# Seven TensorE transposes of a fused layer become DMA transposes on SyncE's queue

### What does this kernel compute?

```
xn = _layernorm(x, axis=-1)
x = x + _L0_attn_ref(xn, ...) + _L0_ffn_ref(xn, ...)

def _act_quant(x):
    scale = 127.0 / jnp.clip(jnp.max(jnp.abs(x), axis=-1, keepdims=True), 1e-05)
    xq = jnp.clip(jnp.round(x * scale), -128.0, 127.0) / scale
gate = jax.nn.silu(_bitlinear(x, w_gate))
up = _bitlinear(x, w_up)
return _bitlinear(gate * up, w_down)
```

### What does the change do?

The 56 block transposes per tile leave TensorE. SyncE issues instead five DMA transposes per tile from SBUF to SBUF: the normalised row, the quantised row and the heads (each 128x1024 bf16, 256 KB), and the quantised product in two halves (each 128x2048 bf16, 512 KB). A DMA moves bf16 and not half of a float, so ScalarE first subtracts the rounding constant in SBUF and writes bf16 (`decode_xq`, `decode_h`). VectorE no longer copies the turned heads out of PSUM. `down` waits for the halves of the product, the first gate group for the quantised row, the projection for the normalised row, and VectorE's `turn_queries` for the heads. The stores of y are issued one pass later in SyncE's order, and one rotary buffer goes.

```diff
-            for t in range(NT + 1):
+            def turn_xn(t):
+                e.wait_ge(Vxn2, t + 1)
+                if t:
+                    e.wait_ge(Tv, t)
+                e.dma_start_transpose(out=blocks(xn2T[:]), in_=xn2b[:]).then_inc(LdXn, 16)
+            def turn_xq(t):
+                e.wait_ge(Sxq, t + 1)
+                if t >= 2:
+                    e.wait_ge(Tu, 8 * (t - 1))
+                e.dma_start_transpose(out=blocks(xqT[t % 2][:]), in_=xq_b[:]).then_inc(LdXq[t % 2], 16)
+            def turn_q(t):
+                e.wait_ge(Sqk, t + 1)
+                if t:
+                    e.wait_ge(Vrot, t)
+                e.dma_start_transpose(out=blocks(qkraw[:]), in_=qk2[:]).then_inc(LdQ, 16)
+            def turn_h(t, half):
+                part = slice(half * 2048, (half + 1) * 2048)
+                e.wait_ge(Shq, 4 * t + 2 * half + 2)
+                if t:
+                    e.wait_ge(Tout, t)
+                e.dma_start_transpose(out=blocks(hqT[:, part]), in_=hq_b[:, part]).then_inc(LdH[half], 16)
+            for t in range(NT + 2):
+                if t < NT:
+                    turn_q(t)
                 if t + 2 < NT:
-                    e.wait_ge(Txq, t + 1)
+                    e.wait_ge(Sxq, t + 1)
                     e.dma_start(out=xb[t % 2][:], in_=x_in[rows(t + 2), :]).then_inc(LdX[t % 2], 16)
+                if t >= 2:
+                    tp = t - 2
                     e.wait_ge(Vy, tp + 1)
                     e.dma_start(out=y_out[rows(tp), :], in_=xr[tp % 2][:]).then_inc(StY[tp % 2], 16)
+                if t + 1 < NT:
+                    turn_xn(t + 1)
+                if 1 <= t <= NT:
+                    turn_h(t - 1, 0)
+                    turn_h(t - 1, 1)
+                if t + 1 < NT:
+                    turn_xq(t + 1)
+                if 2 <= t < NT:
+                    e.wait_ge(StY[t % 2], 16 * (t // 2))
+                    e.dma_start(out=xr[t % 2][:], in_=x_in[rows(t), :]).then_inc(LdR[t % 2], 16)
...
             def down(t, lo, hi):
+                    if m == 16:
+                        e.wait_ge(LdH[1], 16 * (t + 1))
                     if m == 0:
-                        e.wait_ge(Sh, 8 * t + 8)
+                        e.wait_ge(LdH[0], 16 * (t + 1))
...
                 for n in range(8):
-                    if tp >= 0:
-                        turn_h(tp, n)
                     if t < NT:
                         gate(t, n)
-                        if n == 0:
-                            turn_q(t)
-                        if n == 3 and t + 1 < NT:
-                            turn_xn(t + 1)
-                        if n == 6 and t + 1 < NT:
-                            turn_xq(t + 1)
...
+            def decode_xq(t):
+                e.wait_ge(Vxm, t + 1)
+                if t:
+                    e.wait_ge(LdXq[(t - 1) % 2], 16 * ((t - 1) // 2 + 1))
+                e.activation(out=xq_b[:], in_=xb[t % 2][:], func=AF.Identity,
+                             bias=decode[:], scale=1.0).then_inc(Sxq, 1)
+            def decode_h(t, i):
+                part = slice(i * 1024, (i + 1) * 1024)
+                e.wait_ge(Vhq, 2 * t + i // 2 + 1)
+                if t and i % 2 == 0:
+                    e.wait_ge(LdH[i // 2], 16 * t)
+                e.activation(out=hq_b[:, part], in_=h_sb[:, part], func=AF.Identity,
+                             bias=decode[:], scale=1.0).then_inc(Shq, 1)
...
-                    if tp >= 0:
-                        move_h(tp, n)
+                    if tp >= 0 and n < 4:
+                        decode_h(tp, n)
...
-                        if n == 3 and t + 1 < NT:
-                            move_xn(t + 1)
-                        if n == 6 and t + 1 < NT:
-                            move_xq(t + 1)
+                        if n == 5 and t + 1 < NT:
+                            decode_xq(t + 1)
...
             def turn_queries(t):
-                e.wait_ge(Vq, t + 1)
+                e.wait_ge(LdQ, 16 * (t + 1))
...
             def product(t, n):
+                if t:
+                    e.wait_ge(Shq, 4 * (t - 1) + n // 2 + 1)
```

More of the change, by code:

```diff
@@ L14 @@
 F8 = mybir.dt.float8e4
-I16 = mybir.dt.int16
 AF = mybir.ActivationFunctionType
@@ L20 @@
 MAGIC = 12582912.0
-CODE = 16384.0
 NEGM = -3.0e38
@@ L137, in build_nc @@
         xn2T = sb("xn2T", [128, D], BF16)
+        xq_b = sb("xq_b", [128, D], BF16)
         xqT = [sb(f"xqT{i}", [128, D], BF16) for i in range(2)]
@@ L140, in build_nc @@
         qkraw = sb("qkraw", [128, 1024], BF16)
-        rtv = [sb(f"rtv{i}", [64, 1024], BF16) for i in range(2)]
+        rtv = sb("rtv", [64, 1024], BF16)
         krot = [sb(f"krot{i}", [128, 1024], BF16) for i in range(3)]
@@ L150, in build_nc @@
         h_sb = sb("h_sb", [128, DI], F32)
+        hq_b = sb("hq_b", [128, DI], BF16)
         hqT = sb("hqT", [128, DI], BF16)
@@ L162, in bank, with blocks @@
             return pF[:, (i % 4) * 512:(i % 4 + 1) * 512]
-        def low_half(buf):
-            return buf[:].bitcast(BF16).rearrange("p (n two) -> p n two", two=2)
+        def blocks(ap):
+            return ap.rearrange("p (c n) -> p c n", n=128)
         def by_head(ap):
@@ L188, in build_nc @@
         Vst = S("Vst"); Sln0 = S("Sln0"); Sln = S("Sln"); Vxn2 = S("Vxn2"); Vxm = S("Vxm")
-        Txn = S("Txn"); Sxn = S("Sxn"); Txq = S("Txq"); Sxq = S("Sxq")
+        Sxq = S("Sxq")
+        LdXn = S("LdXn")
+        LdXq = [S(f"LdXq{i}") for i in range(2)]
         Tg = S("Tg"); Tu = S("Tu"); Ss = S("Ss"); Vp = S("Vp"); Vhq = S("Vhq")
-        Th = S("Th"); Sh = S("Sh")
+        Shq = S("Shq")
+        LdH = [S(f"LdH{i}") for i in range(2)]
         Tqk = S("Tqk"); Tv = S("Tv"); Sqk = S("Sqk"); Sv = S("Sv")
-        Tq = S("Tq"); Vq = S("Vq"); Vrot = S("Vrot")
+        LdQ = S("LdQ"); Vrot = S("Vrot")
         Tsim = S("Tsim"); Vmax = S("Vmax"); Sx = S("Sx"); Te = S("Te"); Se = S("Se")
@@ L263, in sync_engine @@
+            turn_xn(0)
+            turn_xq(0)
+            for t in range(NT + 2):
+                if t < NT:
+                    turn_q(t)
                 if t + 2 < NT:
-                    e.wait_ge(Txq, t + 1)
+                    e.wait_ge(Sxq, t + 1)
                     e.dma_start(out=xb[t % 2][:], in_=x_in[rows(t + 2), :]).then_inc(LdX[t % 2], 16)
-                if t >= 1:
-                    tp = t - 1
+                if t >= 2:
+                    tp = t - 2
                     e.wait_ge(Vy, tp + 1)
@@ L307, in next_bank @@
                 return pT[b]
[L309 to L326, removed]
-                if n == 0:
[L328 to L343, removed]
             def project(t, half):
                 if half == 0:
-                    e.wait_ge(Sxn, t + 1)
+                    e.wait_ge(LdXn, 16 * (t + 1))
                     if t:
@@ L361, in gate @@
                 if n == 0:
-                    e.wait_ge(Sxq, t + 1)
+                    e.wait_ge(LdXq[t % 2], 16 * (t // 2 + 1))
+                    if t == 1:
+                        e.wait_ge(Ss, 8)
                 elif n == 1 and t >= 2:
@@ L374, in up @@
                     e.wait_ge(Vp, 8 * t + n - 1)
+                elif n == 0 and t == 1:
+                    e.wait_ge(Vp, 8)
                 for k in range(8):
@@ L460, in tensor_engine @@
             e.wait_ge(Vbe, 1)
-            turn_xn(0)
             project(0, 0)
             project(0, 1)
-            turn_xq(0)
             shares = [0, 7, 14, 21, 28, 34, 40, 46, 52, 58, 64]
@@ L516, in next_bank @@
                 return pT[(turn - 1) % 2]
[L518 to L526, removed]
-                             bias=decode[:], scale=1.0).then_inc(Sxq, 1)
[L529 to L533, removed]
+            def decode_xq(t):
[3 more added lines that the diff above has]
+                e.activation(out=xq_b[:], in_=xb[t % 2][:], func=AF.Identity,
+                             bias=decode[:], scale=1.0).then_inc(Sxq, 1)
+            def decode_h(t, i):
[5 more added lines that the diff above has]
+                             bias=decode[:], scale=1.0).then_inc(Shq, 1)
             def move_qk(t):
                 e.wait_ge(Tqk, t + 1)
+                if t:
+                    e.wait_ge(LdQ, 16 * t)
                 src = by_head(pS[0][:])
@@ L574, in scalar_engine @@
             norm_scale(1)
-            move_xn(0)
+            decode_xq(0)
             move_qk(0)
             move_v(0)
-            move_xq(0)
             for t in range(NT + 1):
@@ L581, in scalar_engine @@
                 for n in range(8):
-                    if tp >= 0:
-                        move_h(tp, n)
+                    if tp >= 0 and n < 4:
+                        decode_h(tp, n)
                     if t < NT:
-                        if n == 0:
-                            next_bank()
                         if 8 * t + n >= 2:
@@ L622, in settle @@
                 e.wait_ge(Vc, n_chain)
-            chained(e.memset(decode[:], -CODE))
```

(15 more changed lines are left out.)

### Where does the old version spend its time?

The page is one execution under the profiler, slowest core; times in us unless marked ns, Lnnn a source line. Parts: engine busy times, 40 slices in busy tenths (PEclk is TensorE's granted clock), DMA queues, the critical chain, the costliest instruction groups (busy, mean ns, idle before and its releaser), DMA issues.

```text
span 3917.9 us, 67339 instructions; the slowest of 8 cores (3886.0 to 3917.9 us)
## 1 busy us (share of the span) xinstructions
PE 3572.7 (91%) x23274; PEld 1852.5 (47%) x23340; DVE 2281.6 (58%) x3965; ACT 1654.7 (42%) x2753; POOL 0.2 (0%) x4
## 2 busy tenths in 40 slices
PE   1004999999999999999999999999999999999998
PEld 0002555555555555555555555555555555555454
DVE  5997655555555655565555655556555655556453
ACT  0001444444444444444444444444444444444343
POOL 0000000000000000000000000000000000000000
PEclk6557999999999999999999999999999999999889
DMA  7772000000000000000000000000000000000000
GB/s 239 248 244 75 17 33 33 32 18 33 33 33 17 33 33 33 30 20 33 33 33 22 29 33 33 33 17 33 33 33 23 28 33 33 33 17 33 33 12 23
DMA packets 39978, 180.72 MB, mean 46 GB/s; under 512 B 5091, under 2 KB 5092, under 8 KB 36836
## 3 DMA queue, kind: packets, MB, share of 16 engines
q1 hardware_dynamic: 39652, 176.41, 13.2%
HBM read 142.85 MB, written 33.55 MB: 45 GB/s over the span
## 4 chain that ended last, share of the span: by engine, by line
PE 91%; DVE 5%; issue 2%; DMA 2%; ACT 0%; SPq 0%; DVEq 0%; ACTq 0%
PE pF L376 23%; PE pF L440 23%; PE pF L368 23%; PE pS L354 6%; PE pF L455 3%; PE pT L333 3%; PE pT L409 2%; PE pS L393 2%; DVE stage L661 1%; DVE stage L664 1%; DVE wsums L643 1%; DMA stage<-wgT 1%; PE pF L423 1%; PE pS L356 1%; PE pT L313 1%
## 5 line engine op out<-in xcount | busy, mean ns | idle before, releaser
L440 PE MATMUL pF<-wd,hqT 128*128 128x512 fp8e4 x4096 | 995.9, 381 | 0.7 <-ACT hqT L532 0.7
L368 PE MATMUL pF<-wg,xqT 128*128 128x512 fp8e4 x4096 | 976.4, 382 | 1.4 <-ACT xqT L526 1.4
L376 PE MATMUL pF<-wu,xqT 128*128 128x512 fp8e4 x4096 | 976.4, 382 | 0.0
L761 DVE SCALAR_TENSOR_TENSOR h_sb<-pF,xst,gsb 128x512 f32<-128x512 f32 x512 | 384.4, 751 | 588.4 <-PE pF L376 588.3
L376 PEld LDWEIGHTS pF<-wu,xqT 128*128 128x128 bf16 x4096 | 392.3, 98 | 429.4 <-issue 23.2
L532 ACT ACTIVATE hqT<-pT,decode 128x512 bf16<-128x512 int16 x512 | 351.6, 687 | 545.8 <-PE pT L333 545.7
L368 PEld LDWEIGHTS pF<-wg,xqT 128*128 128x128 bf16 x4096 | 381.4, 98 | 370.4 <-issue 21.4
L590 ACT ACTIVATE gsb<-pF,xst 128x512 f32<-128x512 f32 x512 | 351.9, 687 | 483.0 <-PE pF L368 482.3
L440 PEld LDWEIGHTS pF<-wd,hqT 128*128 128x128 bf16 x4096 | 369.9, 98 | 337.3 <-issue 15.9
L565 ACT COPY expT<-pT 128x384 bf16<-128x384 bf16 (+1 forms) x512 | 241.9, 472 | 431.5 <-PE pF L423 383.6
L800 DVE TENSOR_REDUCE nmax<-pS 128x1 f32<-128x384 f32 (+1 forms) x512 | 277.6, 542 | 122.1 <-PE pS L401 107.1
(11 more groups left out here) (86 smaller groups left out, 2930.0 us busy)
## 6 DMA issues: line engine op xcount, KB each, us to landing
xb<-x SPq DMA_DIRECT2D x64, 512.0 KB, 5.0
xr<-x SPq DMA_DIRECT2D x64, 512.0 KB, 4.2
y<-xr SPq DMA_DIRECT2D x64, 512.0 KB, 2.8
stage<-wgT SPq DMA_DIRECT2D x11, 2048.0 KB, 23.4
stage<-wuT SPq DMA_DIRECT2D x11, 2048.0 KB, 10.9
stage<-wdT SPq DMA_DIRECT2D x11, 2048.0 KB, 11.3
stage<-wqkvT SPq DMA_DIRECT2D x2, 2048.0 KB, 13.8
stage<-woutT SPq DMA_DIRECT2D x1, 2048.0 KB, 24.0
```

The lines of the kernel that those rows point to most:

```text
L368: mm = e.matmul(out=bank(2 * n + 2), lhsT=xqT[t % 2][:, k * 128:(k + 1) * 128], rhs=wg_sb[:, k, n * 512:(n + 1) * 512], start=(k == 0), st ...
L376: mm = e.matmul(out=bank(2 * n + 3), lhsT=xqT[t % 2][:, k * 128:(k + 1) * 128], rhs=wu_sb[:, k, n * 512:(n + 1) * 512], start=(k == 0), st ...
L440: e.matmul(out=bank(nb), lhsT=hqT[:, k * 128:(k + 1) * 128], rhs=wd_sb[:, k, nb * 512:(nb + 1) * 512], start=(k == 0), stop=False)
L761: e.scalar_tensor_tensor(out=h_sb[:, n * 512:(n + 1) * 512], in0=bank(2 * n + 3), scalar=xst[t % 3][:, 26:27], in1=g_sb[n % 2][:], op0=OP. ...
```

### How long did it take before?

| what | value |
|---|---|
| median of 3 runs | 3890.9 us |
| profiled execution, span of the slowest core | 3919.42 us, 3917.9 us |
| TensorE busy | 3572.7 us (91%) |
| VectorE busy | 2281.6 us (58%) |
| ScalarE busy | 1654.7 us (42%) |
| TensorE from 1000 to 2000 us | 999.05 us busy, granted clock 1.00 |
| DMA share from 1000 to 2000 us | 0.09 |
| chain that ended last | TensorE 91%, VectorE 5%, issue 2%, DMA 2% |

### What was expected?

TensorE, busy 999.05 of 1000 us, was taken to bound the main loop. 3890.9 us less 198 us gave 3693 us, plus some 10 us gave 3703 us; the forecast was 3705 us, range 3685 to 3930.

### What happened to the run time?

The kernel now needs 5.1% less time.

The changed kernel takes 3693.9 us against 3891.5 us before; the ratio is 0.949 with a 95% interval of 0.9477 to 0.9503, and 197.6 us are gone. In two of the five executions of the changed kernel one die was granted a mean clock of 0.82 or 0.87 where the other had 0.956, and they took 4255.5 and 4026.8 us; such executions are left out of the times here.

A forecast was written before the change was run, and what follows sets the result against it.

The forecast's parts named there:

- whatever leaves TensorE's order is saved: Main loop: TensorE is busy 999.05 of 1000 us, so work taken from its order is saved unless a new wait appears.
- The size: TensorE's chain: gaps of 0.45 us (three) and 0.22 us (eight) make 3.1 us a pass, 198 us over 64 passes.
- Ten microseconds on top for the first and the last tile: First and last tile: a transfer's latency stands in the open and adds some 10 us.
- the queue has room: DMA queue: seven 256 KB parts at 2.5 us take 17.5 us of the 52 us left per pass; deadlines are loose.
- The way to be slower that the prediction named: DMA queue: two-byte elements four times slower, 10 us a part, 70 us a pass, about 4,840 us; 0.27 with milder forms.

### Why was the prediction right?

The cause of the gain is TensorE's own time for 56 block transposes a pass (seven times eight). TensorE was the bound before, 999 of 1000 us busy, and is the bound after. With the blocks alone put back into its order, read by nobody, and everything else left as changed, the pass went from 51.99 to 55.12 us, exactly the old one, and the kernel took 3886.5 us: 192.6 of the 197.6 us returned. The other 5 us lie ahead of the third pass, and their cause is not isolated.

The prediction went in four steps.

- That whatever leaves TensorE's order is saved if no wait takes its place. Right: the gate and up groups of the changed kernel stand end to end, and TensorE waits for a transposing DMA only at the first tile and the last.
- The size, read from the gaps between the groups of TensorE's chain: 0.45 us for 8 blocks, 0.22 us for 4, three of the one and eight of the other, 3.1 us a pass, 198 us. Measured: 3.13 us a pass, 197.6 us. The busy time of these instructions would have said something else: for the product's blocks alone the page before lists 198.7 us, though they take 64 x 8 x 0.22 = 113 us of TensorE's order. The records overlap, with one another (2048 of 220 ns each would be 450 us) and with their neighbours; the gap in the chain is what one gets back.
- Ten microseconds on top for the first and the last tile. This term was read from no row, it is the one term of the sum that was wrong, and it is nearly the whole distance between 3705 and 3693.9 us. From the end of VectorE's work on the first tile to the first gate group it was 350.7 - 340.4 = 10.3 us before the change and 350.1 - 340.8 = 9.3 us after it: the first transfer lands in 3.1 us, where eight blocks and ScalarE's copy took 2.6 us, and the transfer of the quantised row hides under the projection, where TensorE had waited 1.4 us. At the end, 6.7 us lie between the attention output of the last tile but one and the last `down`, against 5.8 us of turning and copying in turns before. In these 6.7 us the transfer (4.5 us) also stands behind the store of y in SyncE's order, and so behind VectorE's sum for that store (1.3 us). A latency in the open has to be set against the latency that it replaces; here it replaced one of its own size.
- That the queue has room: five transposes were put at 17.5 us of a 52 us pass by the rate of a 512 KB load. The landing times sum to 3.7 + 3.2 + 3.3 + 2 x 3.8 = 17.8 us. The sum is right by luck in its parts: a 256 KB transfer took 3.2 us and not 2.5, one of 512 KB 3.8 us and not 5.0. With every transpose issued twice in series the kernel took 3699.7 us and the pass was unchanged, so the room was at least a factor of two.

The way to be slower that the prediction named, a queue that sets the pace because a part takes four times as long, was a real one. With four transposes in series for each, a pass takes 75.7 us where it was read and the kernel takes 5237.5 us, and the chain runs through the queue. Only its premise did not hold, and its price was too low: it took the pass for the 70 us of the queue's work alone, while in that run about 68 us of transposes a pass (20 landings of 3.0 to 3.8 us) made more than 75 us, since 57 us of transfers and 19 us of `down`, projection and ScalarE's copy stood behind one another. The Trainium skill, "VectorE: DVE Perf Modes", "The three transpose paths", gives 1309 ns for a block of 128x128, by which 56 in series would be an estimated 73 us. The traces differ: 16 blocks land in 3.8 us and 8 in 3.1 to 3.7 us, 0.24 to 0.46 us a block with the fixed part in it. The Trainium skill, "Advanced Engine Details and Errata", "X-Bar Transpose (TRN2)", holds such DMAs to be as fast as regular ones. By the time to landing the traces agree: 512 KB were turned in 3.8 us and loaded in 5.1 us. By the time that the packets took they do not. With every transpose issued twice the queue moved 117.5 MB more, and its packets' share of 16 engines' span went from 34.0% of 3691.6 us to 49.6% of 3698.2 us: an estimated 79 us of one engine for each MB. The 176.4 MB of plain transfers in the kernel before took 13.2% of 3917.9 us, an estimated 47 us for each MB.

What ScalarE and VectorE gained did not count. ScalarE now takes the rounding constant off ahead of the transfer; whether a DMA could have moved the low halves of the floats, as TensorE did, no run here tried. ScalarE's busy time fell from 1654.7 to 1521.3 us, VectorE's from 2281.6 to 2231.3 us; neither is in the chain of the main loop before or after, and with TensorE's blocks put back and their new work kept the pass was the old one.

### What carries over to other kernels?

Where one engine is full without waits, moving work off it to a queue with room was worth here what the work takes in that engine's chain, the gaps between its neighbours, not the busy time of its instructions. Before such a move, lay the new transfers on the pass in the order in which the queue issues them, with the moment at which each is read: the transfers are free up to there (twice the work cost 5.8 us in all) and set the pace beyond it (four times the work cost 1544 us). The pace is then the whole loop, the transfers and what waits for them and feeds them, and not the queue's work alone.

### What did the runs show of the hardware?

- A DMA transpose from SBUF to SBUF is mostly fixed time: 256 KB landed in 3.2 us and 512 KB in 3.8 us, so the second 256 KB cost 0.6 us and an estimated 2.6 us are fixed. In series two halves of 512 KB are 7.6 us and four quarters would be an estimated 12.8 us; no run here had quarters.
- Ordinary transfers beside transposes in one queue: on the cores whose pages are shown the load of x landed in 5.1 us, where it had been 5.0 us, the load of the rows for the sum in 5.0 us against 4.2 us, and the store of y in 3.3 us against 2.8 us. Six other cores of the changed kernel show 3.8 to 4.3, 3.6 to 4.0 and 2.6 to 2.7 us, so no slowing is shown beyond the spread between cores. Where they stood close together longer landings were seen: in the kernel with four transposes in series the first copy of the normalised row, issued at 2515.21 us, 0.54 us behind the store of y and 1.15 us behind the load of x, landed in 6.16 us, its next copy in 3.04 us; and with every transpose twice the store of y landed in 6.0 us.
- Where TensorE idled behind the queue, its granted clock fell. In the kernel with four transposes in series TensorE worked until 2551.4 us and then waited for the second half of the product until 2558.6 us. Stretches of this kernel (us, busy time of each engine, granted clock, DMA share, GB/s):

```profile
2550.00:2552.00 2.00, 1.44 (x13) 0.71 (x11) 1.77 (x3) 0.96 (x2) 0.00 (x0) 1.00 0.13 28
2556.00:2558.00 2.00, 0.00 (x0) 0.00 (x0) 0.00 (x0) 0.00 (x0) 0.00 (x0) 0.50 1.21 274
2558.00:2561.00 3.00, 2.37 (x8) 1.01 (x9) 0.00 (x0) 0.00 (x0) 0.00 (x0) 0.50 0.43 83
2564.00:2574.00 10.00, 10.00 (x89) 5.75 (x86) 3.23 (x12) 5.15 (x12) 0.00 (x0) 1.00 0.43 107
```

The clock fell within the wait, from 1.00 to 0.50. The first matmuls after the wait run at 0.50, the lower level of 1.2 GHz, and take 2.29 us for five, 0.46 us each; from 2564 us the clock is 1.00, 2.4 GHz, where the eight of the projection behind `down` take 1.73 us, 0.216 us each. The mean clock of this kernel's cores was 0.811 to 0.825, against 0.955 to 0.957 in the changed kernel; not all of that is the waiting, as on the core of these stretches TensorE was granted 0.81 from 3110 to 3130 us, where it was busy all the time.
